# A perceiver block on one core: num and the ninth key's scores in another place of the step, the out projection in another PSUM bank

## The edit

- The ninth key's scores leave scores and become score9, which runs after q_half and back_xn; back_xn stands behind q_half, and back_lin ahead of both. ScalarE's drains follow the same order.
- out_job writes ps_x instead of ps_s, back_num stands ahead of it, and back_kv between the two value halves. VectorE makes state ahead of drain_values, and lin ahead of x1.
- Step 0: VectorE drains the first qt before it spreads prob, and takes the statistics of tiles 3 to 7 and the low part of the weights before drain_values; the wait for the rope tables moves from step 1 to step 2.
- Loads: wk comes in two halves, and the others in another sequence with other waits.
- Last step: out_job stands ahead of back_quant on TensorE, and VectorE makes the codes after lin.

```diff
...
     wq_v = a["wq"].rearrange("(k p) n -> p k n", p=P)
+    wk_v = a["wk_t"].rearrange("(c r) d -> r c d", r=P)
     load_x(slice(0, 1), "x0_in")
...
         sp.dma_start(wq[:, :, cols], wq_v[:, :, cols]).then_inc(s[f"wq{j}_in"], 16)
-    sp.dma_start(wk[:, :, :], a["wk_t"].rearrange("(c r) d -> r c d", r=P)).then_inc(s["wk_in"], 16)
+    for j in range(2):
+        sp.dma_start(wk[:, 4 * j:4 * j + 4, :], wk_v[:, 4 * j:4 * j + 4, :]).then_inc(s[f"wk{j}_in"], 16)
     load_x(slice(1, 3), "x12_in")
...
     sp.wait_ge(s["pads_set"], 4)
+    sp.wait_ge(s["keys_t0_in"], 16)
+    load_keys(0)
     sp.wait_ge(s["sc_filled"], 1)
-    load_keys(0)
     sp.dma_start(wv[:, :, :], a["wv"].rearrange("(k p) n -> p k n", p=P)).then_inc(s["wv_in"], 16)
...
     sp.wait_ge(s["wv_in"], 16)
-    load_keys_t(1)
-    broadcast(bo[:, :], "bo", D, "bo_in")
     sp.dma_start(sw_raw[:, :, :], a["swqkv_t"].rearrange("(k p) n -> p k n", p=P)).then_inc(s["sw_in"], 16)
     load_x(slice(3, TILES), "x_in")
-    sp.wait_ge(s["keys_t1_in"], 16)
-    load_keys(1)
+    broadcast(bo[:, :], "bo", D, "bo_in")
+    load_keys_t(1)
     broadcast(gains[:, 0:D], "sgq", D, "self_in")
...
     sp.dma_start(packed[:, :, :], a["packed_t"].rearrange("(k p) n -> p k n", p=P)).then_inc(s["ffn_in"], 16)
+    load_keys(1)
 
...
             sp.wait_ge(s["sc_filled"], t + 1)
+            sp.wait_ge(s["sc9_filled"], t + 1)
             load_keys_t(t + 2)
...
             if t == 0:
-                pe.wait_ge(s["wk_in"], 16)
+                pe.wait_ge(s["wk0_in"], 16)
             if t >= 2:
...
             pe.wait_ge(s["qt_by_dve"], JOBS * t + j - 1)
+            if t == 0 and j == 2:
+                pe.wait_ge(s["wk1_in"], 16)
         for c in range(4):
...
         pe.wait_ge(s["qt_by_dve"], JOBS * (t + 1))
-        if t >= 2:
-            pe.wait_ge(s["state_set"], TB * (t - 1))
-        for k in range(KD):
-            for b in range(TB):
-                last = mm(ps_x[b * NQ:(b + 1) * NQ, 0:1],
-                          qt[:, k, b * NQ // QG:b * NQ // QG + 2, :, 0].rearrange("p g h -> p (g h)"),
-                          keys_t[:, t % 2, k, b, NKV - 1:NKV], start=(k == 0), stop=(k == KD - 1))
-        last.then_inc(s["sc9_filled"], 1)
         if t >= 1:
-            pe.wait_ge(s["x1_set"], t)
+            pe.wait_ge(s["prob_t_set"], t)
+            pe.wait_ge(s["prob9_t_set"], t)
         for c in range(CH):
...
         last.then_inc(s["sc_filled"], 1)
+
+    def score9(t):
+        if t >= 1:
+            pe.wait_ge(s["x1_set"], t)
+        for k in range(KD):
+            for b in range(TB):
+                last = mm(ps_x[b * NQ:(b + 1) * NQ, 0:1],
+                          qt[:, k, b * NQ // QG:b * NQ // QG + 2, :, 0].rearrange("p g h -> p (g h)"),
+                          keys_t[:, t % 2, k, b, NKV - 1:NKV], start=(k == 0), stop=(k == KD - 1))
+        last.then_inc(s["sc9_filled"], 1)
 
     def transpose_scores(t):
...
     def out_job(t):
...
             pe.wait_ge(s["wo_in"], 16)
+            pe.wait_ge(s["sc9_set"], 1)
+        else:
+            pe.wait_ge(s["state_set"], TB * t)
         pe.wait_ge(s["att_by_act"], t + 1)
...
                 pe.wait_ge(s["att_by_dve"], t + 1)
-            last = mm(ps_s[:, 0:D], att[:, c, :], wo[:, c, :], start=(c == 0), stop=(c == HP - 1))
+            last = mm(ps_x[:, 0:D], att[:, c, :], wo[:, c, :], start=(c == 0), stop=(c == HP - 1))
         last.then_inc(s["o_filled"], 1)
...
             transpose_xn(1)
-        if u >= 0:
-            back_xn(u)
         if w >= 0:
...
         q_half(t + 1, 0)
+        if u >= 0:
+            back_xn(u)
+        score9(t)
         transpose_scores(t)
...
         value_half(t, 0)
+        if u >= 0:
+            back_kv(u)
         value_half(t, 1)
         if u >= 0:
-            back_kv(u)
+            back_num(u)
         out_job(t)
-        if u >= 0:
-            back_num(u)
 
     def last_step(t):
...
         scores(t)
+        back_lin(w)
         back_xn(u)
-        back_lin(w)
         pe.wait_ge(s["state_set"], TB * u)
-        keep_clock(8, pairs[0][0])
+        score9(t)
+        keep_clock(7, pairs[0][0])
         transpose_scores(t)
...
         back_num(u)
+        out_job(t)
         back_quant(w)
-        out_job(t)
 
     def tail():
         u, w, z = TILES - 1, TILES - 2, TILES - 3
+        back_lin(w)
         back_ffn(z)
-        back_lin(w)
         back_xn(u)
...
     def step(t):
...
         front = t + 1 < TILES
-        if u >= 0:
-            back_xn(u)
         if w >= 0:
...
             drain_xn(1)
-        drain_scores(t)
         if front:
             drain_q(t + 1, 0)
+        if u >= 0:
+            back_xn(u)
+        drain_scores(t)
         if z >= 0:
...
             back_qf(u)
-        drain_values(t)
         if t == 0:
...
                 copy(sw_hi[:, k, :], sw_raw[:, k, :]).then_inc(s["sw_hi_set"], 1)
+        drain_values(t)
         if not front:
...
         dve.wait_ge(s["o_filled"], t + 1)
-        V.tensor_tensor(x1[:, t % 2, :], ps_s[:, 0:D], x_bo[:, :], ALU.add).then_inc(s["x1_set"], 1)
+        V.tensor_tensor(x1[:, t % 2, :], ps_x[:, 0:D], x_bo[:, :], ALU.add).then_inc(s["x1_set"], 1)
         dve.wait_ge(s["x1_set"], t + 1)
...
     def step(t):
...
         front = t + 1 < TILES
-        take_score9(t)
         take_scores(t)
+        if 1 <= t < TILES - 2:
+            front_norm(t + 2)
         if u >= 0:
             b_xn_low(u)
-        if 1 <= t < TILES - 2:
-            front_norm(t + 2)
+        take_score9(t)
         softmax_off(t)
...
             front_norm(2)
+        if t == 2:
+            dve.wait_ge(s["rope_set"], 5)
         if w >= 0:
...
             dve.wait_ge(s["self_in"], 16 * 7)
-            dve.wait_ge(s["rope_set"], 5)
         if u >= 0:
...
             back_x2(w)
+        if t == 0:
+            drain_qt(1, 0)
         spread_prob(t)
-        if front:
+        if front and t:
             drain_qt(t + 1, 0)
...
             drain_mix(t, j)
+        if t == 0:
+            dve.wait_ge(s["x_in"], 16)
+            front_moments(range(3, TILES))
+            wqkv_low()
         if w >= 0:
...
             back_dq(w)
+        if u >= 0:
+            back_state(u)
         drain_values(t)
         if u >= 0:
-            back_state(u)
-        if t == 0:
-            wqkv_low()
+            back_lin(u)
         back_x1(t)
-        if u >= 0:
-            back_lin(u)
         back_norm(t)
-        if t == 0:
-            dve.wait_ge(s["x_in"], 16)
-            front_moments(range(3, TILES))
         if t == 1:
...
     def last_step(t):
         u, w, z = t - 1, t - 2, t - 3
-        take_score9(t)
         take_scores(t)
         b_xn_low(u)
+        take_score9(t)
         softmax_off(t)
...
         back_state(u)
+        drain_values(t)
+        back_lin(u)
         back_f_norm(w)
...
         back_dq(w)
-        drain_values(t)
-        back_lin(u)
         back_x1(t)
...
     pool.wait_ge(s["bo_in"], 16)
+    pool.wait_ge(s["x_in"], 16)
     residual(0)
+    front_rstd(range(3, TILES), 3)
     back_norm(0)
-    pool.wait_ge(s["x_in"], 16)
-    front_rstd(range(3, TILES), 3)
     prepare_self()
...
```

More of the change, by code:

```diff
@@ L225, in y_bank @@
             return pairs[0][1][:, 0:D] if u == TILES - 2 else ps_y[:, 0:D]
-        names = """idle_set x0_in x12_in x_in ident_in const_in wq0_in wq1_in wk_in wv_in wo_in bo_in self_in sw_in ffn_in
+        names = """idle_set x0_in x12_in x_in ident_in const_in wq0_in wq1_in wk0_in wk1_in wv_in wo_in bo_in self_in sw_in ffn_in
             keys_t0_in keys_t1_in keys0_in keys1_in half_set pads_set sw_hi_set sw_lo_set ident16_set rope_set codes_set fw_set
```

## What the kernel has to compute

```python
x = x + xattn(layernorm(x), ctx, Wq, Wkv, Wout, bout)   # 16 heads of 64, mask j % n_q == i, softmax
x = x + attn(layernorm(x), Wqkv, ...)                   # rmsnorm of q, k; rope; relu; linear attention; rmsnorm
x = x + ffn(layernorm(x), packed_weight, scale, bias)   # 8-bit row quantisation, ternary weights

def attn core:
    vk  = einsum('bhlp,bhld->bhpd', vpad, kf)
    res = einsum('bhpd,bhld->bhlp', vk, qf)
    out = rmsnorm((res[..., :-1] / (res[..., -1:] + eps)) @ Wout.T + bout, gout)
```

## Where the time went without the edit

| what | value |
|---|---|
| median of 3 runs | 267.16 us (264.69 to 267.74) |
| profiled execution | 267.7 us, span 265.9 us |
| TensorE matmul busy | 244.0 us, 92% |
| TensorE weight load busy | 217.8 us, 82% |
| VectorE (DVE) busy | 177.7 us, 67% |
| ScalarE (ACT) busy | 89.2 us, 34% |
| GpSimd (POOL) busy | 71.9 us, 27% |
| granted TensorE clock | 1.00 throughout |
| HBM traffic | 97 GB/s over the span, 334 to 363 GB/s in the busiest slices of the first 53 us |

### Its profile

How to read it: one execution, slowest core, us unless ns; L and a number is a source line. 1 busy time by engine, 2 the same in 40 slices (tenths; PEclk the granted TensorE clock), 3 DMA queues, 4 the chain that set the end, 5 groups by cost and what they waited for, 6 DMA issues and landing times.

```text
span 265.9 us, 8708 instructions
## 1 busy us (share of the span) xinstructions
PE 244.0 (92%) x3745; PEld 217.8 (82%) x3745; DVE 177.7 (67%) x442; ACT 89.2 (34%) x208; POOL 71.9 (27%) x130
## 2 busy tenths in 40 slices
PE   6979889879989999999999998999999979988884
PEld 5978878769889989899899987999989867866652
DVE  2265626765478776887588655976697747865985
ACT  2324440346024610563046503471156203511210
POOL 3010011482015601380128100550137011901341
PEclk9999999999999999999999999999999999999999
DMA  6918998941231041304040314004000000000001
GB/s 196 363 25 334 305 362 214 353 172 47 114 108 57 2 161 51 135 0 163 2 158 22 123 40 156 25 4 161 2 22 4 0 2 2 22 2 4 17 2 39
DMA packets 9925, 26.42 MB, mean 99 GB/s; under 512 B 1152, under 2 KB 6560, under 8 KB 7840
## 3 DMA queue, kind: packets, MB, share of 16 engines
q1 hardware_dynamic: 9888, 25.87, 28.4%
HBM read 24.82 MB, written 1.05 MB: 97 GB/s over the span
## 4 chain that ended last, share of the span: by engine, by line
PE 68%; DMA 12%; DVE 8%; issue 5%; SPq 4%; POOL 1%; ACT 1%; POOLq 0%; DVEq 0%
PE ps_s L498 10%; PE ps_s L412 6%; PE pair1a L486 5%; PE pair1a L387 5%; PE pair1b L486 4%; PE pair0a L387 4%; PE pair1a L460 4%; PE pair0b L359 3%; PE pair0a L359 3%; DMA keys_t<-in_ctx_t 3%; DMA wv<-in_wv 3%; DMA packed<-in_packed_t 3%; DMA wk<-in_wk_t 3%; PE pair0a L460 2%; PE pair0b L460 2%
## 5 line engine op out<-in xcount | busy, mean ns | idle before, releaser
L498 PE MATMUL ps_s<-wo,att 128*128 128x256 f32 x128 | 29.7, 385 | 0.0
L498 PEld LDWEIGHTS ps_s<-wo,att 128*128 128x128 f32 x128 | 23.7, 190 | 3.9 <-issue 0.2
L1344 POOL TENSOR_TENSOR b_var<-b_mv,ln_eps 128x1 f32<-128x1 f32 x8 | 1.5, 191 | 90.3 <-DVE b_mv L985 90.3
L741 ACT ACTIVATE b_xn_hi<-ps_z 128x256 fp32r<-128x256 f32 x8 | 3.1, 384 | 64.7 <-PE ps_z L332 64.7
L412 PE MATMUL ps_s<-qt,keys_t 128*32 128x64 f32 x1024 | 19.3, 229 | 3.7 <-issue 3.5
L412 PEld LDWEIGHTS ps_s<-qt,keys_t 128*32 128x32 f32 x1024 | 18.1, 151 | 4.2 <-issue 3.9
L387 PE MATMUL pair1a<-q_sb,wk 64*128 64x128 f32 x128 | 18.2, 283 | 3.1 <-DVE qt L912 2.7
L387 PEld LDWEIGHTS pair1a<-q_sb,wk 64*128 64x128 f32 x128 | 15.4, 187 | 5.5 <-issue 4.6
L387 PE MATMUL pair1b<-q_sb,wk 64*128 64x128 f32 x128 | 18.5, 285 | 0.0
L460 PE MATMUL pair0b<-prob_t,keys 64*128 64x128 f32 x128 | 18.4, 284 | 0.0
L460 PE MATMUL pair1b<-prob_t,keys 64*128 64x128 f32 x128 | 17.9, 280 | 0.0
(11 more groups left out here) (213 smaller groups left out, 694.4 us busy)
## 6 DMA issues: line engine op xcount, KB each, us to landing
keys_t<-in_ctx_t SPq DMA_DIRECT2D x8, 1028.0 KB, 6.5
keys<-in_ctx_k SPq DMA_DIRECT2D x8, 1024.0 KB
wq<-in_wq SPq DMA_DIRECT2D x2, 512.0 KB, 4.5
wk<-in_wk_t SPq DMA_DIRECT2D x1, 1024.0 KB, 7.7
wv<-in_wv SPq DMA_DIRECT2D x1, 1024.0 KB, 8.0
wo<-in_wo SPq DMA_DIRECT2D x1, 1024.0 KB, 10.0
out<-x SPq DMA_DIRECT2D x8, 128.0 KB, 1.7
sw_raw<-in_swqkv_t SPq DMA_DIRECT2D x1, 768.0 KB, 9.4
```

The source lines that it names most:

```text
L498: last = mm(ps_s[:, 0:D], att[:, c, :], wo[:, c, :], start=(c == 0), stop=(c == HP - 1))
L741: return nc.scalar.activation(o, i, ACT.Copy)
L1344: g.tensor_tensor(mean, src, eps[:, 0:n], ALU.add).then_inc(s[mean_s], 1)
```

## Forecast, written ahead of the run

The prediction took TensorE, busy 92% of the span, as the wall. Gains of 5.4 us from idle time in steps 0, 1 and the last, less 1.4 us in the middle, gave 4.0 us: 263.2 us, range 260.0 to 266.5.

## On the chip

Change in run time: -1.5%.

The changed kernel took 264.89 us (median of 16 runs, 260.71 to 270.75) against 267.35 us before (16 runs, 263.53 to 269.87). It is 0.9847, 95% interval 0.9808 to 0.9886, about 4.1 us less; the medians of all runs lie 2.5 us apart. The profiled execution took 262.24 us, span 260.0 us against 265.9 us before.

What follows compares the result with a forecast made beforehand.

Steps and rivals of the forecast that it cites:

- main term: Steps 0, 1 and the last step: the idle time of TensorE left there is what the change can win, about 5.4 us.
- The gaps at the ends: Steps 0, 1 and last: TensorE's waits for qt, sc_keys, the rope wait and the codes shrink, together about 5.4 us.
- qt drain: Steps 0 and 1: TensorE waits 1.03 us for DVE's drain of qt behind the spreading of prob; the change swaps them.
- rope wait: Steps 0 and 1: TensorE waits 1.68 us because DVE stood there for 2.66 us; it moves to step 2, loads come earlier.
- 0.5 us of small ones: Some 0.5 us more may come from wk in two halves and from the end of the wait for x1 before scores.
- The price of the middle: Middle steps: b_xn_hi comes behind the q drain on ScalarE; charged 0.2 to 0.3 us in each of six steps, 1.4 us.

## Review

### Why the prediction was right

It forecast 263.2 us, 4.0 us less than before. Measured was a ratio of 0.9847 (0.9808 to 0.9886), 4.1 us less, with medians of 264.89 us against 267.35 us. The way of the change and its main term were right. That the sum came out so near was in part luck: a price that was too small and a gain that was not foreseen cancelled.

**The main cause.** The gain comes from waits of TensorE at the two ends of the kernel, as forecast. With the new loads, the side work of step 0 and the new place of the last codes, but the middle steps as before, the kernel took 0.9859 (0.9786 to 0.9932) of the time before: as much as the whole change gains, as far as these intervals tell. With the new order of the middle steps alone it took 1.0078 (1.0028 to 1.0127), part of which its profile puts down to a granted clock of 0.5 to 0.9 in pieces of steps 0 and 1. The ratios do not divide the gain between the two ends (with out_job ahead of back_quant in the last step, and that alone, the kernel took 0.9862, 0.9793 to 0.9932); the profiles do. This table gives microseconds of TensorE's timeline in the three profiles, from the start of scores (or of the ninth key's products, where they come first) of one step to that of another, and in brackets the part of it that was waits marked "issue", in which TensorE waits for nothing that the profile names:

| stretch | before | after | both ends changed, old middle order |
|---|---|---|---|
| steps 0 and 1 | 57.4 (1.0) | 54.0 (0.7) | 52.6 (0.3) |
| steps 2 to 6 | 142.8 (2.1) | 143.3 (0) | 143.5 (2.9) |
| last step and tail | 50.2 (1.4) | 47.3 (0) | 48.5 (1.1) |

Without the issue waits, the changed ends (last column against the first) take 4.1 us less in steps 0 and 1 and 1.5 us less in the last step and tail. The first of these is uncertain by about a microsecond: the kernel with the last step alone changed, which has the old code in steps 0 and 1, took 55.3 us there without an issue wait, where the kernel before took 56.4 without its own.

**The gaps at the ends: right.** The forecast summed three gaps of TensorE in steps 0 and 1 (1.03 us for a qt drain, 0.94 us for sc_keys, 1.68 us behind the rope wait), 1.27 us for the codes in the last step and 0.5 us of small ones, 5.4 us. In the trace after, the first three have become 0.2 us in sum and the fourth is gone; the table gives 4.5 to 5.6 us for both ends together.

**The price of the middle: too small, and in another place.** The forecast charged 0.2 to 0.3 us in each of six steps, 1.4 us, since b_xn_hi now waits behind the q drain on ScalarE and back_qk would wait for what follows from it. That wait is there, but it is 0.08 us, and the products of back_qk make it up at once: from the start of back_out to the end of back_qk a middle step took 2.32 us before and after. Still each middle step without an issue wait grew by 0.5 to 0.7 us, 2.6 us in steps 2 to 6. The forecast took the work of TensorE in the middle steps to be the same, and there it failed: the time is in TensorE's own queue. From the start of the ninth key's products (before) or of scores (after) to the second q_half it went from 7.5 to 7.8 us: score 9 by itself takes 0.35 us where it took 0.21 us ahead of scores, and the rest is spread over the products that got new neighbours. From the first value half to the end of the step it went from 8.5 to 8.7 us: back_kv in the middle splits the value halves, which take 3.80 us in sum where they took 3.65, and back_num takes 0.60 us where it took 0.49. Step 1 pays more: there back_qk waits 0.7 us for b_xn_lo. Steps 0 and 1 took 53.3 us with the new order and 52.3 us with the old one, each without the issue waits, so in all the new order cost some 3.6 us.

**What the forecast did not see: waits for instructions.** It took the middle steps for full. The trace before has issue waits of 0.79, 1.32 and 1.40 us in scores of steps 2, 5 and 7 and of 1.01 us in the values of step 0; in the trace after only one of 0.73 us is left, in step 1. The 3.8 us between them hide the price of the middle, some 3.6 us. That is why the two errors did not show in the sum.

The order itself does not remove these waits; they belong to places in TensorE's stream, one in every 256 instructions. Adding 256 matmuls and 256 weight loads took two more instruction packets. Adding 16 tiny products in an idle stretch, with the old middle order, moved three waits by exactly 16 matmuls (from 70, 14 and 3 before the end of scores to 86, 30 and 19). Adding 112 took the waits out of scores in steps 2 and 5 of the old order. And in all ten traces the 27 waits of 0.3 us or more stand behind 192 or 193 instructions of TensorE more than a multiple of 256, and end 1.2 to 1.6 us after an instruction packet has landed. In the changed order the ninth key's products stand behind scores, so scores begins 32 instructions earlier in the stream, and the places that lay in scores of steps 2 and 5 fall behind it. The place in scores of step 7 stays there and costs nothing: TensorE reached it 5.7 us after the place before it, and 3.8 us before the change. From step 2 on, all 15 waits of the ten traces were at places reached within 3.8 us of the one before.

The Trainium skill, "Runtime: NRT & Kernel Launch", section "Instruction fetch mechanics", says that each engine's instructions are refilled in blocks of 256. The trace agrees: 512 more instructions, two more packets. The same section of the Trainium skill says that the cost of crossing a block is "mostly hidden". At most places of this case it is: 276 of the 303 in the ten traces cost under 0.3 us. In scores, whose matmuls follow each other every 17 ns (128 in 2.2 us), 24 of 80 places cost 0.3 to 1.9 us from step 1 on and up to 3.39 us in step 0; the other three waits were in values (1.01 us), q_half (2.49 us) and back_lin (0.51 us).

**What stays open.** How the change and the kernel without its middle order compare with each other to better than half a per cent: the intervals of the ratios overlap. How much of the wider scatter of the changed kernel (260.7 to 270.8 us) comes from a wait in scores of step 0 with a low clock behind it: two kernels with the new order (1.74 and 2.94 us) and one with the old (3.39 us) showed that, the profile of the changed kernel did not. Why eight of the 23 places reached within 3.8 us cost nothing.

### What to carry to other kernels

Where an engine is busy over 90% and its steps look full, sum the gaps of the first and the last step one by one: here they were worth 4 to 5 us, and a new order of the full steps cost 0.6 us each. Count the waits marked "issue" in both traces before you credit a new order with the difference: they depend on where a stretch of short instructions falls in the stream, so that any instruction added or moved ahead of it can move or hide them. And when a reordering splits a run of like products, charge each split 0.1 to 0.15 us, as measured here, and not only the waits for other engines.

### What the runs showed of the hardware

- An instruction packet brings 256 instructions to TensorE (two more packets for 512 more instructions), and a stretch of 17 ns matmuls can wait 0.3 to 1.9 us for one from step 1 on. All 27 such waits of ten traces, those in other products with them, stand 256 instructions or a multiple of that apart, to within one.
- From step 2 on, TensorE waited at 15 of the 23 places that it reached within 3.8 us of the place before, and at none of the 217 that it reached later.
- A wait of 1.74 us in step 0 was followed by a granted clock of 0.50 (1.2 GHz), and q_half took 3.36 us there against 2.05 us at full clock. Waits of 2.94 and 3.39 us in step 0 came with 0.50 as well; waits of 1.29 and 0.41 us there left it at 1.00. The waits of 0.79 to 1.40 us in steps 2, 5 and 7 of the kernel before left it at 1.00.
- Small costs of an order on TensorE: the 16 matmul instructions of the ninth key took 0.35 us by themselves and 0.21 us ahead of scores; the two value halves 3.80 us with back_kv between them and 3.65 us one behind the other.
